# Which engine masks two score tiles of a graph attention kernel on eight cores

### Which function is being tuned?

```python
mask = adjacency_matrix.astype(jnp.float32) + jnp.eye(n, dtype=jnp.float32) > 0
for l in range(3):                                   # x is 1024 x 256 on each core
    si = x @ attn_w[l, :d]
    sj = x @ attn_w[l, d:]
    scores = si[:, :, None] + sj[:, None, :] + attn_b[l]
    scores = jnp.where(scores >= 0, scores, 0.2 * scores)
    scores = jnp.where(mask, scores, -jnp.inf)
    attn = jax.nn.softmax(scores, axis=-1)
    agg = jnp.einsum('bij,bjd->bid', attn, x)
    h = layernorm(x + agg, g1[l], beta1[l])
    ff = gelu(h @ W1[l] + b1[l]) @ W2[l] + b2[l]
    x = layernorm(h + ff, g2[l], beta2[l])
```

### What does the change do?

In layers 1 and 2 VectorE also masks tile 4 (`UR` is 4) of the first half, which GpSimd masked before. In the second half of all three layers VectorE masks tile 2 in place of tile 3; tile 6 of layer 0 stays with VectorE. So GpSimd has two masks fewer and VectorE two more, over the whole kernel, and three masks change their place.

```diff
-        DVE_MASKS = [((0,) if l == 0 else (), (3, 6) if l == 0 else (3,))[half] for l in range(L) for half in range(HALVES)]
+        DVE_MASKS = [((0,) if l == 0 else (UR,), (2, 6) if l == 0 else (2,))[half] for l in range(L) for half in range(HALVES)]
```

### What did one profiled run look like?

How to read it: one execution, slowest core, us unless ns; L and a number is a source line. 1 busy time by engine, 2 the same in 40 slices (tenths; PEclk the granted TensorE clock), 3 DMA queues, 4 the chain that set the end, 5 groups by cost and what they waited for, 6 DMA issues and landing times.

```text
span 331.5 us, 5468 instructions; the slowest of 8 cores (328.7 to 331.5 us)
## 1 busy us (share of the span) xinstructions
PE 302.7 (91%) x1822; PEld 212.4 (64%) x1822; DVE 271.1 (82%) x719; ACT 230.2 (69%) x397; POOL 205.4 (62%) x321
## 2 busy tenths in 40 slices
PE   2367999999999889999999989999999999999996
PEld 0346888568478677846847867784673775455484
DVE  3999798798899989779889998967998867948531
ACT  2797777894777576779377758678928665856842
POOL 0517496797867669757686766979989666500000
PEclk9997999999999999999999999999999999999999
DMA  6899700520210000024121002100520000000101
GB/s 177 251 362 260 215 3 8 158 90 0 74 56 0 2 0 1 1 65 135 57 79 50 0 0 82 47 2 2 168 87 0 3 0 1 2 0 0 63 2 63
DMA packets 11437, 21.28 MB, mean 64 GB/s; under 512 B 1425, under 2 KB 8081, under 8 KB 11282
## 3 DMA queue, kind: packets, MB, share of 16 engines
q1 hardware_dynamic: 11120, 20.88, 20.1%
q10 hardware_dynamic: 290, 0.07, 0.1%
HBM read 19.89 MB, written 1.05 MB: 63 GB/s over the span
## 4 chain that ended last, share of the span: by engine, by line
PE 51%; DVE 24%; issue 8%; POOL 8%; ACT 7%; DMA 2%; DVEq 0%; ACTq 0%
PE ff L1461 9%; PE agg L1397 9%; PE agg L1437 8%; PE work L1437 8%; DVE prob L617 5%; PE ff L1513 5%; DVE junk L533 4%; POOL rstd L350 3%; DVE prob L672 2%; PE ff L1397 2%; PE work L1492 2%; PE agg L1477 2%; PE work L1513 2%; ACT prob L1126 2%; DMA h<-in_x 2%
## 5 line engine op out<-in xcount | busy, mean ns | idle before, releaser
L1397 PE MATMUL agg<-X,prob 128*128 128x257 f32 x288 | 69.3, 390 | 4.4 <-ACT prob L1076 4.3
L1461 PE MATMUL ff<-w2s,prob 128*128 128x256 f16 x576 | 65.2, 273 | 0.6 <-DVE prob L672 0.6
L391 POOL TENSOR_TENSOR prob<-prob,nbr_t 128x512 f32<-128x512 f32 x43 | 51.3, 1214 | 19.4 <-DVE prob L617 19.3
L1397 PEld LDWEIGHTS agg<-X,prob 128*128 128x128 f32 x288 | 53.6, 193 | 13.8 <-ACT prob L1076 7.0
L1461 PEld LDWEIGHTS ff<-w2s,prob 128*128 128x128 f16 x576 | 55.7, 98 | 9.0 <-DVE prob L672 1.2
L1437 PE MATMUL work<-inT,w1s 128*128 128x512 f16 x192 | 45.5, 379 | 1.5 <-DVE prob L672 0.8
L1437 PE MATMUL agg<-inT,w1s 128*128 128x512 f16 x192 | 44.9, 379 | 1.6 <-DVE prob L672 1.5
L1076 ACT ACTIVATE prob<-prob,s 128x512 f32<-128x512 f32 x48 | 33.5, 715 | 16.8 <-POOL prob L391 16.6
L1029 ACT ACTIVATE h<-h,shift,rstd 128x256 f32<-128x256 f32 x48 | 27.3, 594 | 18.6 <-POOL shift L367 14.1
L350 POOL TENSOR_TENSOR rstd<-var_e,neg_half 128x1 f32<-128x1 f32 (+1 forms) x60 | 36.3, 605 | 4.7
L349 POOL TENSOR_TENSOR var_e<-mv,eps_row 128x1 f32<-128x1 f32 (+1 forms) x60 | 15.9, 265 | 36.9 <-DVE mv L725 11.5
(11 more groups left out here) (172 smaller groups left out, 568.0 us busy)
## 6 DMA issues: line engine op xcount, KB each, us to landing
chunk<-in_w SPq DMA_DIRECT2D x20, 512.0 KB, 4.4
prob<-in_adj SPq DMA_DIRECT2D x8, 512.0 KB, 14.3
row_s<-in_rows SPq DMA_DIRECT2D x1, 1536.0 KB, 22.0
h<-in_x SPq DMA_DIRECT2D x2, 512.0 KB, 5.9
nbr<-in_x SPq DMA_DIRECT2D x2, 512.0 KB, 5.0
attn_row<-in_attn_rows SPq DMA_DIRECT2D x1, 512.0 KB, 21.5
out<-nbr_t SPq DMA_DIRECT2D x2, 256.0 KB, 2.1
out<-nbr_t SPq DMA_DIRECT2D x4, 128.0 KB, 1.9
```

Source lines behind the costliest of these rows:

```text
L391: pool.tensor_tensor(prob[:, 1 - half, t], prob[:, 1 - half, t], nbr_t[:, t, half * U:(half + 1) * U], ALU.subtract)\
L1397: ins = pe.matmul(sum_bank[half][r][:, 0:D + 1], prob[:, 1 - half, t, r * P:(r + 1) * P], X[:, t, :], start=(t == 0 or bool(near) and t == ...
L1461: ins = pe.matmul(ff[r % 2][:, 0:D], hid[:, k, i, r * P:(r + 1) * P], w2s[:, slot, j, k], start=(k == 0 and i + j == 0), stop=(k == KH - 1 ...
```

### What were the times without the change?

| | us |
|---|---|
| median of 3 runs | 334.05 (333.69 to 351.69) |
| the profiled execution's own time | 333.27 |
| its span, slowest core (cores 328.7 to 331.5) | 331.5 |
| PE busy | 302.7 (91%) |
| DVE busy | 271.1 (82%) |
| ACT busy | 230.2 (69%) |
| POOL busy | 205.4 (62%) |

### What happened to the run time?

Slower: a run takes 1.5% more time than it did.

| | before | after |
|---|---|---|
| median, us | 334.00 (4 runs) | 338.85 (4 runs) |
| ratio, 95% interval | | 1.0146 [1.0131, 1.0161] |
| profiled execution's own time, us | 333.27 | 338.93 |
| its span, slowest core, us | 331.5 | 337.1 |

The kernel became 4.9 us slower, within 2% of the time before and outside the range that was given (333.6 to 337.4 us). One execution on each side was slow (351.69 and 353.91 us, the latter with two cores at a granted clock of 0.91), as was one of the runs further down (355.44 us, two cores at 0.91), and every ratio leaves such executions out.

What follows compares the result with a forecast made beforehand. The prediction took VectorE's program order to bound the later layers. It added 0.8 us in each of two layers and nothing in layer 0: 334.05 + 1.6 = 335.6 us, range 333.6 to 337.4 us.

Steps and rivals of the forecast that it cites:

- "The added mask costs VectorE about 0.8 us" and the second half begins 0.6 us later: First half, layers 1 and 2: mask ahead of the second half's guard costs VectorE 0.8 us; second half begins 0.6 us later.
- GpSimd rests 0.4 us and its last mask comes 1.0 us later: Second half, layers 1 and 2: GpSimd's masks end at 125.4, tile 3 comes at 125.9; last mask about 1.0 us later.
- What follows moves by 0.6 to 1.0 us, say 0.8: Sums, statistics and first norm after the second half's masks move by 0.8 us in each of two layers: 1.6 us.
- In layer 0 only the place of one mask moves, which I put at nothing: Layer 0: only one mask changes its place, expected to cost nothing.
- The path: Layers 1 and 2: VectorE's program order bounds them; the second half's last four score tiles stand on the chain ending last.

### Why was the prediction wrong?

**The direction was right, the size was not.** Forecast were +1.6 us, 335.6 us; measured were +4.9 us, 338.85 us. The step that failed is the cost of VectorE's masks: the prediction costed them as instructions with a duration of their own, 0.9 us at tile 2, and put layer 0 at nothing. The runs showed 1.55 us at tile 2 in all three layers, a loss of 0.85 us in layer 0, and a wait of 0.6 us in the first half's guard of layers 1 and 2, which the prediction did not have. The main cause of the outcome is that a VectorE instruction that reads two operands from SBUF waits until the GpSimd instruction in flight has ended, and that the change put such instructions where GpSimd had just begun one.

The same mask on VectorE took 0.69 us with GpSimd at rest, 0.90 us when issued late in a GpSimd mask, and 1.55 us when issued early in one. When tile 2's mask was issued one instruction later instead, behind the next tile's scores, the second half's change cost nothing that could be told (333.83 us beside 333.67, ratio interval 0.9999 to 1.0018), against 2.6 us when issued directly behind its own tile's scores.

The Trainium skill states this on the page "SBUF — State Buffer", in the section "Who interferes with whom": "A DVE instruction with two SBUF inputs contends with a GpSimd instruction that reads SBUF". The summary of rules on the same page of the Trainium skill says that the second of the two to issue blocks until the first has finished. The traces agree: issued 0.99, 0.46 and 0.33 us before the end of GpSimd's mask, in the kernel after, in the one with tile 2's mask behind the scores of tile 3, and in the kernel before, VectorE's mask ended 0.56 or 0.57 us after it each time; and the scores (L617), which read one operand from PSUM and one from SBUF, kept their 0.66 us from start to start beside the same masks.

**Step by step.**

- *"The added mask costs VectorE about 0.8 us" and the second half begins 0.6 us later.* The mask cost 0.74 us, and 0.2 us of it came back, because the second half's scores had been waiting a little for TensorE, not for the guard alone: TensorE began that broadcast 0.31 us after the guard before and 0.05 us after it now. That makes 0.53 us and was a good forecast. Missing was the other half: without GpSimd's mask of tile 4, its product for the last tile of the layer before (L408) moved up against the first half's guard (the per-row values, made from the row maxima, that the scores of tile 4 wait for), whose second step then took 0.76 us in place of 0.15. Per layer that is 0.6 us. With that product placed behind GpSimd's mask of tile 5, the first half's change alone cost 1.1 us in place of 2.1.
- *GpSimd rests 0.4 us and its last mask comes 1.0 us later.* GpSimd rested 1.29 us. The arithmetic took 0.9 us for VectorE's mask at tile 2, a duration read where only the end of a GpSimd mask was in the way; it was 1.55 us, and tile 3's scores came some 0.6 us later than counted. The rest of the difference is small: the end of GpSimd's second mask was put at 125.4 with the mean of seven masks (1.21 us), where two in a row end at 125.27, and 125.9 less 125.4 is 0.5, not 0.4. Counted from the first step of the first half's guard, on core 2, GpSimd's last mask ended 2.0 us later than before (21.88 us, before 19.86): 1.14 us from the first half (0.53 us that was forecast and 0.61 us that was not), 0.88 us from the second.
- *"What follows moves by 0.6 to 1.0 us, say 0.8."* The shift was passed on in full: the first statistics moved by 2.0 us per layer, as GpSimd's last mask did.
- *"In layer 0 only the place of one mask moves, which I put at nothing."* This failed outright, and the prediction gave no reason for it. From the second half's first scores to the first hidden product layer 0 took 0.85 us more: VectorE's two masks of the second half took 1.54 and 0.89 us, beside 0.88 and 0.69 before. The second, of tile 6, did not change its place: it had been issued just ahead of a GpSimd mask, and now came behind the start of one. TensorE's first two row groups of the second half had worked without a gap before, but the exponentials of the last tiles were only just ahead of them. These came about 0.8 us later, and the two row groups took 7.81 us in place of 6.98.
- *The path.* That VectorE's order and the end of GpSimd's masks set the start of the next products in layers 1 and 2 was right. In layers 1 and 2 of all six kernels the first statistics (L654) began 0.20 to 0.22 us after GpSimd's last mask of the second half; the sums before them (L649) read two SBUF operands as well, and that they wait for that mask for the same reason is read from the traces, not tried by a run.

The parts add up within the noise: the first half's change alone 2.1 us, the second half's alone 2.6 us, both 4.9 us. By layers, layer 0 has 0.85 us (forecast: nothing) and layers 1 and 2 have 2.0 us each (forecast: 0.8).

Open is one thing: in layers 1 and 2 the 0.87 us that the second half's change costs goes both through VectorE's longer mask (0.65 us) and through GpSimd's rest behind it. No run separated the two, as one instruction causes both.

### What carries over to other kernels?

Before an elementwise instruction moves from GpSimd to VectorE, look at which GpSimd instruction is in flight at the moment at which it will be issued, and add what is left of that one; a duration read elsewhere in the trace holds only for its own phase. Look also at what moves up on the engine that was relieved, and which two-operand steps of the other engine it will then meet. Here the cure was a place one instruction later: it cost nothing that could be told, and GpSimd had its next tile in time. Whether it serves elsewhere has to be read from that kernel's own timeline.

### What did the runs show of the hardware?

- The length of the wait follows from the instruction in flight, not from the size of the one that waits. A guard step over 128x4 elements, 0.15 us by itself, took 0.76 us beside a GpSimd product over 128x256 (0.72 us), and the guard step before it 0.98 us beside a GpSimd mask over 128x512 (1.15 us), of which 0.97 us were left.
- It works in both directions. GpSimd's mask lasts 1.15 us alone and two in a row took 2.27 us; seven with VectorE's mask and sums beside them took 8.49 us, 1.21 us each. The longest single mask in the trace before was 1.70 us. It stands in layer 0 beside VectorE's mask of tile 6, which was issued at 46.56 us, just ahead of it, and took its 0.69 us as if GpSimd had rested.
- GpSimd's masks in a row do not shut VectorE out: behind the one in flight VectorE's mask came first, and GpSimd's next mask, of tile 2 in the kernel before, took 1.61 us in place of 1.15.
